# Half-size transposed scores first, key copies moved to ScalarE, and half of layer 0's rows normalised inside the first feed-forward

## The edit

In each slot the transposed scores of kb 1 are written ahead of those of kb 0, and the exponentials and the causal cut follow that order. Stacks and projections move from banks 2 and 3 to banks 6 and 7, the grouped-query layers' turned keys from bank 7 to bank 4, and the weighed values from bank 6 to bank 3. ScalarE copies the turned keys of these layers in VectorE's place, and it and GpSimd split a pair of context tiles one slot later. One weight sum at the start moves to ScalarE, the first row statistics of a pair in layers 1 and 3 move two slots earlier, and row tiles 4 to 7 of layer 0 are normalised and turned within the chunks of the feed-forward. Hunks that only rename a semaphore or follow the new order in a wait of the loads are left out.

```diff
@@ -63,6 +63,8 @@
 
+LATE_ROWS = {6: (4, 5), 8: (6, 7)}
+
 
@@ -103,8 +105,8 @@
 COLS = [(2, 2), (6, 2)]
-QKV_BANK = 2
-KEYS_BANKS = {True: (7, 1), False: (4, 2)}
+QKV_BANK = 6
+KEYS_BANKS = {True: (4, 1), False: (4, 2)}
 MAX_BANK = {True: 5, False: 0}
@@ -140,7 +142,7 @@
 
-    return 6 if U + 2 + g % 2 < RUN else 4
+    return 3 if U + 2 + g % 2 < RUN else 4
 
@@ -635,7 +638,7 @@
                     if l == 0 and n == 0:
-                        pe.wait_ge(*tern_ready.at(0, need_gate_up[j]))
+                        pe.wait_ge(*tern_ready.at(0, need_gate_up[j] - (j == 0)))
                         if j == HC0 - 1:
@@ -644,6 +647,8 @@
                         pe.wait_ge(*w_low.at(3, 4 + j // 4))
+                if which == 1 and l == 0 and e == 0:
+                    pe.wait_ge(*tern_ready.at(0, need_gate_up[0]))
                 key = (("gate", "up")[which], l, n, j)
@@ -848,7 +853,7 @@
 
-                if g == 0 and kb == 0:
+                if g == 0 and kb == 1:
                     pe.wait_ge(m_rows[u % 2], 32 * (4 * l + u // 2 + 1))
@@ -871,7 +876,7 @@
                 else:
-                    pe.wait_ge(*B.emptied(("ST", l, u, g, 1)))
+                    pe.wait_ge(*B.emptied(("ST", l, u, g, 0)))
                 for tau in range(2):
@@ -909,11 +914,11 @@
                 l, u = unit(r, U)
-                scores_cols(l, u, g, 0)
+                scores_cols(l, u, g, 1)
                 if G + LEAD < RUN * GROUPS:
                     scores_rows(r, G + LEAD, 0)
                     scores_rows(r, G + LEAD, 1)
-                scores_cols(l, u, g, 1)
+                scores_cols(l, u, g, 0)
                 filled_out = False
@@ -965,6 +970,8 @@
                         weight_sum(2)
+                    if e in LATE_ROWS:
+                        transposes(0, LATE_ROWS[e], banks=(2, 3))
                     if e == C - 5:
@@ -992,7 +999,8 @@
                 turn_max(0, 0, 6)
-                turn_stacks(0, 1, 0)
+                turn_queries(0, 1, 0, 2)
+                turn_keys(0, 1, 0, 7)
                 scores_rows(0, GROUPS, 0, (4, 2))
@@ -1066,10 +1074,9 @@
             pe.wait_ge(ident_in, 16)
-            transposes(0, range(6), banks=(4, 5, 6, 7))
+            transposes(0, range(4), banks=(4, 5, 6, 7))
             weight_sum(0)
             weight_sum(1)
-            transposes(0, (6, 7), banks=(4, 5, 6, 7))
             ffn0()
@@ -1103,6 +1110,12 @@
                         nc.scalar.activation(xT_hi[:, :, tok], ps, copy).then_inc(xT_high.sem, 1)
+
+            def weight_sum(m):
+
+                act.wait_ge(ffn_in[m], 16)
+                nc.scalar.activation(W0_whole[m][:, 0, 0:HID0].rearrange("p (k o) -> p k o", k=OCT), compact0[m][:], ACT.Abs,
+                                     accum_out=absum[:, m:m + 1]).then_inc(gate_summed.sem, 1)
 
@@ -1352,6 +1367,14 @@
 
+            def take_key_stacks(l, u, half):
+
+                if GQA[l]:
+                    key = ("kT", l, u, half)
+                    act.wait_ge(*B.filled(key))
+                    nc.scalar.activation(A[l].kT[u % 2][:, A[l].key_step * half, :], B.tensor(key)[:, 0:SEQ],
+                                         copy).then_inc(B.empties(key), 1)
+
             def exponentials(r, G, kb):
@@ -1381,12 +1404,16 @@
                 U, g = divmod(G, GROUPS)
+                exponentials(r, G, 1)
                 exponentials(r, G, 0)
-                exponentials(r, G, 1)
+                if pair_turned(G - 1) is not None:
+                    context_high(r, pair_turned(G - 1))
                 if g == 0 and U + 1 < RUN:
                     take_stacks(*unit(r, U + 1), 1)
+                    take_key_stacks(*unit(r, U + 1), 1)
                 if g == 2 and U + 2 < RUN:
                     take_stacks(*unit(r, U + 2), 0)
+                    take_key_stacks(*unit(r, U + 2), 0)
                 if g < 2 and U + 2 < RUN:
@@ -1415,8 +1442,6 @@
                     take_pv(r, G - 1)
-                if pair_turned(G) is not None:
-                    context_high(r, pair_turned(G))
                 if r == 1 and U == 2:
@@ -1426,10 +1451,13 @@
             act.wait_ge(*ones_set.at(0, 3))
-            transposes(0, range(6))
+            act.wait_ge(ident_in, 16)
+            nc.scalar.activation(ident_r[:], ident[:], copy).then_inc(mask_set.sem, 1)
+            weight_sum(0)
+            transposes(0, range(3))
             round_source(0)
+            transposes(0, (3,))
             round_source(1)
-            transposes(0, (6, 7))
             ffn0()
@@ -1443,13 +1471,15 @@
 
-            def row_statistics(l, b):
-                for t in (2 * b, 2 * b + 1):
+            def row_statistics(l, b, tiles=(0, 1)):
+                for t in [2 * b + tau for tau in tiles]:
                     if l == 0:
                         dve.wait_ge(x_in[b], 16)
                     else:
                         dve.wait_ge(*x_done.at(l - 1, t + 1))
                     v.bn_stats(stats[:, t, :], x[:, t, :]).then_inc(ln_stat.sem, 1)
+                if tiles[-1] == 0:
+                    return
                 for t in (2 * b, 2 * b + 1):
@@ -1498,6 +1528,15 @@
                 v.tensor_scalar(w, w, ROUND - 1.0, ROUND + 1.0, ALU.max, ALU.min).then_inc(tern_clipped.sem, 1)
+
+            def first_pieces():
+
+                clip_source(0)
+                ternary(0, 1)
+                transposed_low(0, 2)
+                transposed_low(0, 3)
+                clip_source(1)
+                ternary(1, 2)
 
@@ -1654,24 +1693,26 @@
             def ffn0():
-                clip_source(0)
-                clip_source(1)
                 dve.wait_ge(signs_in, 32)
-                ternary(0, after_step[1])
-                for t in range(4, TILES):
-                    transposed_low(0, t)
+                first_pieces()
+                ternary(2, after_step[1])
                 for e in range(2 * HC0):
                     if e == 1:
                         weight_sum(2)
                         weight_mean(2)
+                    if e + 2 in LATE_ROWS:
+                        row_statistics(0, LATE_ROWS[e + 2][0] // 2)
+                    if e + 1 in LATE_ROWS:
+                        scale_rows(0, LATE_ROWS[e + 1][0] // 2)
                     if e == 2:
                         dve.wait_ge(const_in, 16 * CONSTS)
-                        v.tensor_copy(ident_r[:], ident[:]).then_inc(mask_set.sem, 1)
                         v.tensor_copy(cut_rows[:], cut_rows_f[:]).then_inc(mask_set.sem, 1)
                         v.tensor_copy(cut_keys[:], cut_keys_f[:]).then_inc(mask_set.sem, 1)
                     if e + 2 < HC0 + LAG[0]:
                         ternary(after_step[e + 1], after_step[e + 2])
                     hidden(0, e)
+                    for t in LATE_ROWS.get(e, ()):
+                        transposed_low(0, t)
                     if HC0 < e <= HC0 + 4:
@@ -1850,9 +1891,9 @@
                     row_max(r, G + LEAD, 1)
-                if g == 0 and U + 1 < RUN:
+                if g == 0 and U + 1 < RUN and not GQA[unit(r, U + 1)[0]]:
                     take_key_stacks(*unit(r, U + 1), 1)
-                if g == 2 and U + 2 < RUN:
+                if g == 2 and U + 2 < RUN and not GQA[unit(r, U + 2)[0]]:
                     take_key_stacks(*unit(r, U + 2), 0)
@@ -1885,8 +1926,10 @@
                     rope(*unit(r, U + 3), 0)
+                if g == 1 and U % 2 == 1 and 3 <= U <= 9:
+                    row_statistics(2 * r + 1, (U - 3) // 2, (0,))
                 if g == 3 and U % 2 == 1 and 3 <= U <= 9:
-                    row_statistics(2 * r + 1, (U - 3) // 2)
+                    row_statistics(2 * r + 1, (U - 3) // 2, (1,))
                 if g == 0 and U % 2 == 0 and 4 <= U <= 10:
@@ -1906,19 +1949,12 @@
             scale_rows(0, 0)
-            row_statistics(0, 2)
             scale_rows(0, 1)
+            weight_sum(1)
+            weight_mean(0)
+            weight_mean(1)
             transposed_low(0, 0)
             transposed_low(0, 1)
-            row_statistics(0, 3)
-            weight_sum(0)
-            scale_rows(0, 2)
-            weight_sum(1)
-            transposed_low(0, 2)
-            transposed_low(0, 3)
-            weight_mean(0)
-            weight_mean(1)
-            scale_rows(0, 3)
             ffn0()
@@ -2018,7 +2054,7 @@
                 u, g = divmod(gi, GROUPS)
-                for kb in range(2):
+                for kb in (1, 0):
                     pool.wait_ge(*B.emptied(("ST", l, u, g, kb)))
@@ -2054,8 +2090,8 @@
                     wo_low_part(2 * r, g)
-                if pair_turned(G) is not None:
-                    context_low(r, pair_turned(G))
+                if pair_turned(G - 1) is not None:
+                    context_low(r, pair_turned(G - 1))
 
@@ -2093,11 +2129,13 @@
             pool.wait_ge(*ones_set.at(0, 3))
-            for b in range(SEQS):
+            for b in range(2):
                 inverse_deviation(0, b)
```

(15 more changed lines are left out.)

## What the kernel has to compute

```python
x = L0_attn_hidden_states
xn = _layernorm(x, axis=-1)
s = _L0_attn_ref(xn, ...)
g = _silu(_L0_ffn_ref(xn, ...))   # ternary weights: scale = mean(|W|), clip(round(W / scale), -1, 1) * scale
x = x + s * g
# layers 1, 2 and 3: the same with an int4, a block-scaled and a low-rank feed-forward
...
# attention of a layer
scores = jnp.einsum('bhsd,bhtd->bhst', q, k) / jnp.sqrt(jnp.float32(HEAD_DIM))
scores = jnp.where(causal[None, None], scores, jnp.finfo(scores.dtype).min)
attn = jax.nn.softmax(scores, axis=-1)
out = jnp.einsum('bhst,bhtd->bhsd', attn, v)
```

## Where the time went without the edit

| what | value |
|---|---|
| time before, median of 3 | 1286.04 us (1285.77 to 1291.15) |
| the profiled execution | 1287.96 us, span 1286.2 us |
| PE busy | 1153.2 us (90%) |
| VectorE (DVE) busy | 832.1 us (65%) |
| ScalarE (ACT) busy | 641.8 us (50%) |
| GpSimd (POOL) busy | 490.9 us (38%) |
| 190 to 350 us, attention of layer 0: PE, DVE, ACT busy | 142.65, 124.86, 96.94 of 160 us |
| 850 to 1020 us, attention of layer 2: PE, DVE, ACT busy | 147.86, 130.49, 106.60 of 170 us |
| first 25 us: PE, DVE busy | 8.09, 18.64 us |

### One profiled run, no edit

The page is one execution under the profiler, slowest core; times in us unless marked ns, Lnnn a source line. Parts: engine busy times, 40 slices in busy tenths (PEclk is TensorE's granted clock), DMA queues, the critical chain, the costliest instruction groups (busy, mean ns, idle before and its releaser), DMA issues.

```text
span 1286.2 us, 22381 instructions
## 1 busy us (share of the span) xinstructions
PE 1153.2 (90%) x8476; PEld 856.2 (67%) x8476; DVE 832.1 (65%) x1362; ACT 641.8 (50%) x1122; POOL 490.9 (38%) x692
## 2 busy tenths in 40 slices
PE   3999998989899899879999999998888888897997
PEld 3788877766656565546688887776666666675574
DVE  8743468886776755684644466538888778676543
ACT  3334357565555554553233433427755565566653
POOL 1000027454321111132555544506754565555642
PEclk7999989999999999989999999999999999999997
DMA  7000010030000100011242222201001000010000
GB/s 263 1 1 1 1 34 3 2 109 2 2 2 1 38 1 1 26 36 41 74 148 98 83 90 74 74 34 52 3 2 41 2 3 34 2 47 2 1 33 33
DMA packets 15260, 48.06 MB, mean 37 GB/s; under 512 B 2858, under 2 KB 6959, under 8 KB 14388
## 3 DMA queue, kind: packets, MB, share of 16 engines
q1 hardware_dynamic: 15156, 46.63, 10.4%
HBM read 44.00 MB, written 2.10 MB: 36 GB/s over the span
## 4 chain that ended last, share of the span: by engine, by line
PE 65%; DVE 15%; ACT 12%; issue 6%; DMA 1%; POOL 1%; POOLq 0%; ACTq 0%; DVEq 0%; SPq 0%
PE bank L662 19%; PE bank L778 14%; PE bank L692 9%; PE bank L906 8%; ACT probs L1364 6%; PE bank L881 4%; DVE negmax L1795 4%; PE bank L795 3%; PE bank L829 2%; ACT pv L1374 2%; PE bank L861 1%; PE bank L809 1%; DVE stats L1452 1%; DVE pvT L1821 1%; DVE W_lo_whole L1577 1%
## 5 line engine op out<-in xcount | busy, mean ns | idle before, releaser
L1795 DVE TENSOR_REDUCE negmax<-bank 128x4 f32<-128x1024 f32 (+1 forms) x256 | 250.1, 1016 | 78.8 <-PE bank L838 56.6
L1364 ACT ACTIVATE probs<-bank 128x1024 f32<-128x1024 f32 (+1 forms) x256 | 210.8, 862 | 27.2 <-PE bank L861 22.2
L2025 POOL TENSOR_SCALAR_AFFINE_SELECT probs<-probs 128x512 f32<-128x512 f32 x192 | 124.1, 665 | 116.5 <-ACT probs L1364 115.7
L1994 POOL TENSOR_TENSOR scaled<-pvT,recip 128x128 f32<-128x128 f32 x128 | 55.9, 437 | 286.2 <-DVE recip L1823 283.3
L1946 POOL TENSOR_TENSOR W_lo<-W_lo_whole,W_hi 128x512 fp32r<-128x512 f32 x84 | 117.1, 1423 | 99.3 <-ACT W_hi L1116 99.3
L829 PE MATMUL bank<-kT,qT 64*128 64x256 f32 (+1 forms) x1024 | 103.2, 295 | 24.4 <-DVE negmaxT L1813 8.4
L881 PE MATMUL bank<-probs,V 128*32 128x256 f32 (+1 forms) x2048 | 117.2, 346 | 4.0 <-DVE negmax L1795 2.7
L861 PE MATMUL bank<-qT,kT 64*128 64x256 f32 (+1 forms) x640 | 111.7, 378 | 4.7 <-DVE h_lo_whole L1623 1.8
L1374 ACT ACTIVATE pv<-bank 128x256 f32<-128x256 f32 x128 | 49.1, 383 | 132.5 <-PE bank L881 132.3
L829 PEld LDWEIGHTS bank<-kT,qT 64*128 64x128 f32 x1024 | 83.2, 187 | 44.3 <-issue 19.4
L1116 ACT ACTIVATE W_hi<-W_lo_whole 128x1536 fp32r<-128x1536 f32 x28 | 41.7, 1489 | 131.1 <-DVE W_lo_whole L1577 131.1
(11 more groups left out here) (203 smaller groups left out, 2686.9 us busy)
## 6 DMA issues: line engine op xcount, KB each, us to landing
W_lo_whole<-in_w SPq DMA_DIRECT2D x28, 768.0 KB, 4.1
Wqkv_lo_whole<-in_Wqkv SPq DMA_DIRECT2D x6, 768.0 KB, 7.0
Wo_lo_whole<-in_Wo SPq DMA_DIRECT2D x4, 1024.0 KB, 5.0
Wqkv<-in_Wqkv SPq DMA_DIRECT2D x2, 1536.0 KB, 7.0
Wdown_whole<-in_Wd SPq DMA_DIRECT2D x1, 2816.0 KB, 14.6
x<-in_x SPq DMA_DIRECT2D x4, 512.0 KB, 5.2
out<-x SPq DMA_DIRECT2D x8, 256.0 KB, 2.0
V_lo_whole<-in_V SPq DMA_DIRECT2D x1, 1408.0 KB, 5.8
```

Source lines behind the costliest of these rows:

```text
L1364: nc.scalar.activation(A[l].probs[gi % 2][kb][:, :, q0 - kb * A[l].probs1:].rearrange("p (b h) q -> p b h q", b=2), B.tensor(key)[:, :, 0: ...
L1795: v.tensor_reduce(A[l].negmax[u % 2][:, qb, :].rearrange("p (b h) -> p b h", b=2)[:, :, 2 * g:2 * g + 2], B.tensor(key)[:, :, 0:2 * nk].re ...
L2025: gp.affine_select(out=blk, in_=blk, compare_op=ALU.is_ge, fill=0.0, base=0, pattern=[[0, 4], [1, P]], channel_multiplier=-1).then_inc(cau ...
```

## A guess before measuring

TensorE was taken to bound the grouped-query slots. From 1286 us, minus 20 (projections), minus 5 (stacks), plus 3 (keys' bank), minus 7 (start) gave 1257 us, 8 times in 10 between 1243 and 1274.

## Measured

New time over old: 0.984, so faster.

The changed kernel took 1266.38 us (median of 4 runs, 1263.06 to 1270.54) against 1288.60 us for the kernel before in the same session (4 runs, 1285.77 to 1295.77). The ratio is 0.984, 95% interval 0.9803 to 0.9878: about 20.6 us of 1288.6 us gained.

The account below looks back on a forecast made before the run.

Parts of the forecast that it names:

- TensorE, not VectorE, is the bound in the slots: Grouped-query layers' slots: TensorE sets the pace, writing transposed scores and scores by rows, then waiting for the first half's banks.
- The rival by which VectorE sets the pace: Slots: row maxima queue late, keys' turn waits 1 us in some 48 stack slots; about 1307 us; chance of slower 0.04.
- TensorE's waits for the exponentials ahead of projections and ahead of stacks both go: Slots: half-size tile first, its exponential (about 0.5 us) ends before TensorE's large tile; waits of 23.5 and 21.6 us go.
- 20 of the 23.5 us ahead of projections are gained, by the order: Projection slots: enough matmuls hide the later large exponential, so 20 of 23.5 us of waiting are gained.
- A new wait in the stack slots returns most of the gain there: 5 us are kept, less 3 us at the keys' bank: Stack slots: new wait of 0.2 to 0.4 us leaves 5 of 21.6 us; keys' shared bank coming free late costs 3.
- 7 us at the start, and the late rows fit into VectorE's free time: Start: shorter VectorE queue brings first gate matmul from 27.82 to near 21 us; late rows fit VectorE's first-chunk free time.

## Review

### Why the prediction was right in its direction and range, and too low by 9 us

The forecast was 1257 us, from 29 us of gain; the changed kernel measured 1266.38 us, and its ratio of 0.984 is 20.6 us of gain. The main cause of the gain is the order of the two transposed-score tiles with the banks that follow it. With that alone put back the kernel measured 0.9933 of the time before in place of 0.984, a loss of 12 us, and alone in the kernel before it measured 0.9928, a gain of 9.3 us. The new start is worth about 4.6 us (0.9876 without it) and the later split of the context tiles about 2.6 us (0.986 without it), both with intervals that overlap that of the changed kernel; the split alone in the kernel before gained 4.4 us (0.9966). The move of the key copies from VectorE to ScalarE is worth nothing that shows (0.9826 without it).

Below, a stack slot is one in which TensorE turns the next stacks of queries and keys, and a projection slot one of those between them, in which it mostly writes the next projection. There are 42 of each in the sums for layers 0, 2 and 3.

**TensorE, not VectorE, is the bound in the slots.** Right for their sum. With the key copies back on VectorE, 4.9 us more work for it in layer 0's stretch, the stretch went from 168.13 to 168.27 us. The rival by which VectorE sets the pace, for 1307 us, did not come. In single slots VectorE does hold TensorE: one projection slot of layer 0, in which a row tile of the next layer is also turned, took 8.07 us before, with a wait of 1.3 us for VectorE ahead of that turn, and 6.42 us after. The order alone left it at 7.68 us and the split alone at 7.54 us, and the changed kernel with the order, the split or the key copies put back took 6.63, 6.50 and 6.72 us, so most of this gain hangs on none of the three alone. What the earlier row statistics do for it was not tried.

**TensorE's waits for the exponentials ahead of projections and ahead of stacks both go.** Right. Ahead of projections they fell from 23.5 to 4.4 us, ahead of stacks from 21.6 to 6.7 us, and with the order put back they were 21.0 and 21.6 us again.

**20 of the 23.5 us ahead of projections are gained, by the order.** The size came near, partly by luck; as the gain of the order it was mis-sized. The projection slots took 255.5 us before and 232.9 us after, 22.6 us less. With the order alone put back they took 245.1 us, so the order is worth 12.2 us of this; alone in the kernel before it gained 10.1 us there. The later split, which the prediction did not price at all, gained 6.4 us there alone. Two things in the traces say why the order's part is smaller than its waits. First, a wait's row counts an idle stretch, not what starts earlier: in one projection slot of layer 0 a wait of 0.92 us went, and the projection came 0.45 us earlier after the slot's first scores, as the large tile now stands last on TensorE, right ahead of the projection. Second, part of the wait had another origin. In the kernel before, ScalarE copied the values (0.38 us) and then the high part of a context tile (0.42 us) at the end of every second slot, ahead of the next slot's first exponential. In that same projection slot the exponential started 0.85 us after its scores had ended. With the split alone moved behind the exponentials it started 0.55 us after them, and over the span the waits ahead of projections fell from 23.5 to 13.9 us and those ahead of stacks hardly (21.6 to 20.8 us).

The Trainium skill's page "PSUM — Partial Sum Buffer", section "Engine vs sequencer instructions", says that ScalarE's queue is strictly first in, first out. The trace agrees: the exponential started 0.31 us after the start of the copy ahead of it, though its scores had been complete for longer, and it came earlier when that copy was moved.

**A new wait in the stack slots returns most of the gain there: 5 us are kept, less 3 us at the keys' bank.** The mechanism was right, the size was not: nothing was kept. The stack slots took 222.4 us before and 225.3 us after, and 222.5 us in the kernel with the key copies put back, whose layer 2 ran at a granted clock of 1.00 in place of 0.99. In layer 0 alone, at 1.00 in both, they went from 76.2 to 74.7 us. One stack slot of layer 0 lost its wait of 0.38 us, got two new ones of 0.19 and 0.20 us, and took 3.64 us against 3.54 us: the weighed values wait for the large exponential, whose bank they now use, and the next scores for the query copies behind it. Over the span these two kinds of wait come to 1.2 and 3.8 us, where they were nothing and 1.2 us. At the keys' bank the turn waits 3.8 us for row maxima where it waited 1.1 us, near the 3 us forecast. With the order alone in the kernel before that wait was 6.6 us, so the other moves hold it down. Which does is open: the kernels with the key copies or the split put back show 3.5 and 3.3 us, and both keep the row statistics that were also moved. The statistics were not tried alone.

**7 us at the start, and the late rows fit into VectorE's free time.** The first half is right in size, the second is the step that failed. The first gate matmul moved from 27.82 to 22.01 us, and to 20.57, 20.71 and 20.74 us in the other three kernels with the new start; over all eight traces it came at 21.0 us with the new start and 28.0 us with the old one. But the six chunks 4 to 9 of the feed-forward, into which the late rows went, take 36.5 us in place of 33.1 us in every trace. Of these 3.4 us, 2.1 us are TensorE's own turning of the late row tiles, which now stands in a stretch where TensorE is the bound and which the prediction left out. Another 1.4 us are two waits for hidden tiles on VectorE: one of 0.81 us behind the scaling of two late rows, and one of 0.57 us before the first work on a late row in these chunks, when only ternary weights stood ahead of the hidden tile. At the 241st gate and up matmul the four kernels with the new start stand at 105.7 us on average and the four with the old one at 109.4 us: 3.7 us are kept. VectorE was busy for only 27.8 of the 36.5 us, so on average it had room. But in this stretch of the changed kernel's timeline the scaling of two late rows and then the ternary weights stand ahead of a hidden tile, and TensorE waits 0.81 us for it:

```profile
53.47 1.00 DVE L1508 TENSOR_SCALAR xn<-x,moments,rstd 128x512 f32<-128x512 f32 x2
...
54.73 1.77 DVE L1560 SCALAR_TENSOR_TENSOR Wgate<-compact,sign_in 128x340 fp32r<-128x340 f32 x4
56.42 1.77 DVE L1560 SCALAR_TENSOR_TENSOR Wup<-compact,sign_in 128x340 fp32r<-128x340 f32 x4
58.11 0.68 DVE L1551 SCALAR_TENSOR_TENSOR Wdown<-Wdown_whole,sign_hid 128x512 fp32r<-128x512 f32 x1
58.71 0.74 DVE L1628 SCALAR_TENSOR_TENSOR h_lo_whole<-bank,tscale,silu 128x512 f32<-128x512 f32 x1
...
59.51 0.50 PE L667 MATMUL bank<-xT_hi,Wup 128*128 128x512 f32 x1 [0.81 <-DVE h_lo_whole L1628]
```

I had judged VectorE's room from averages of longer stretches. Whether the rows fit two chunks later was not tried.

**Not foreseen: the later split makes an output projection wait.** At the end of layer 3's attention TensorE waits 3.41 us for the low part of a context tile on GpSimd, and the stretch of the last seven slots takes 41.7 us against 37.5 us, at a granted clock of 0.96 and 0.95. With the split put back it takes 35.3 us, at 0.98, and the wait is gone. So the move gives back here a good part of what it gains in the slots.

By stretches of the two traces the change adds up so: the slots of layers 0, 2 and 3 together shortened by 18.5 us, 3.7 us are kept at the start (on average over the eight traces), and 4.2 us are lost at the end, which is 18.0 us; the interval of the ratio allows 15.7 to 25.4 us. The 18.5 us are a fall of TensorE's idle time in these slots by 23.2 us (60.0 to 36.8 us) and a rise of its busy time by 4.7 us. Other stretches of the two traces differ as well, but not as the change would have it: layer 1's slots from the 33rd weighing to the 64th went from 233.3 to 230.6 us, and the six other traces took 230.9 to 233.9 us whatever they had of the change. The shares of the slots' 18.5 us do not add up cleanly: in layer 0 the order alone gained 4.7 us and the split alone 2.2 us, 6.9 of 8.0 us, but in layer 2 the order alone took 2.6 us longer and the whole change 4.6 us less. How much of that is the clock (0.98 with the order alone, 0.99 with the whole change, 1.00 before) and how much a real dependence on the other moves is open.

### What to carry to other kernels

Where two tiles of unequal size hand their banks on, write the small one first if something waits for the banks, and then look at what the large one delays in its place; count a removed wait by when the next work starts, not by its row's total (here 8.5 us for 31.5 us of waits). On an engine that takes its work in order look for a copy that stands between the end of one stage and the first critical operation of the next, and when it is moved later, check the last stage, where its result has no slack. Work moved out of a start-up phase into a loop needs free time in those very iterations, read from a timeline, and on every engine that it uses: here 2.1 of the 3.4 us lost were work on the engine that was the bound.

### What the runs showed of the hardware that I had not expected

- The time at which work starts is a poor guide where the clock still changes. The same 64 gate and up matmuls from the first on took 22.80 and 22.95 us in the traces of the kernel before and of the changed kernel, and 20.22 to 21.06 us in the six others. In the first two, 20 of the 64 matmuls lasted longer than 0.55 us, in the others 7 to 11; at a granted clock of 1.00 one such matmul lasts 0.39 us. This follows the run and not the new start, while the 96 behind them repeated within 0.07 us for each start.
- The last stretch, behind the 128th weighing, has the same number of instructions on every engine in all eight traces, and took 63.5 us in the kernel before at a granted clock of 0.86, and 58.7 us in the changed kernel at 0.97, with TensorE busy for 56.0 and 51.1 us. Of the six others, four took 63.2 to 63.4 us (0.88), one 61.6 us (0.90) and one 58.7 us (0.96), and which of them did does not follow the parts of the change that they had. So these 4.9 us of difference between the two traces go with the clock and are no gain of the change.
- Two stretches with the same work can differ by a late load. In the changed kernel's trace a weight chunk of layer 2's feed-forward kept TensorE waiting for a transfer, and the matmuls behind it ran at a lower granted clock, 0.77 against 1.00: 7.31 us for 24 matmuls against 5.44 us for the next group of 24. This is the chain of waits there:

```profile
648.36 6.01 DMA W_lo_whole<-in_w
654.39 1.77 DVE W_lo_whole L1616
656.21 1.36 issue
658.30 7.31 PE bank L667 x24
...
668.33 5.44 PE bank L667 x24
```

From the 64th to the 65th weighing this trace took 268.5 us and the other seven 261.0 to 265.5 us, so a profile's span alone would have misjudged the change by several microseconds in that one stretch.
